# An LSTM with residual, solved by sweeps: Z from fp16 parts of x and Wx, loads on two queues, and another order at the end

## The chip, the cores and the metric

The kernel runs on the 8 cores of one Trainium2 chip, one batch element on each core, without exchange between them. The metric is the device time of the slowest core in microseconds. Each core has TensorE (PE, with weight loads shown as PEld), VectorE (DVE), ScalarE (ACT), GpSimd (POOL) and SyncE (SP), which here only issues loads and stores.

## The reference

```python
xW = jnp.einsum('ntd,dg->ntg', x, Wx) + b            # n=8, t=512, d=256, g=4*256
c0 = jnp.zeros_like(h0)
def step(carry, xw_t):
    prev_h, prev_c = carry
    a = xw_t + prev_h @ Wh
    i = sigmoid(a[:, :Hd]); f = sigmoid(a[:, Hd:2*Hd])
    o = sigmoid(a[:, 2*Hd:3*Hd]); g = tanh(a[:, 3*Hd:])
    next_c = f * prev_c + i * g
    next_h = o * jnp.tanh(next_c)
    return ((next_h, next_c), next_h)
# hs over the 512 steps, from h0; the result is x + hs
```

x is (8, 512, 256), h0 (8, 256), Wx and Wh (256, 1024), all fp32.

## The kernel before, in words

**Sweeps in place of steps.** The 512 steps are not run one after the other. The kernel guesses all h, computes all gates from the guess, runs c along time with one scan instruction, and gets all h anew: one *sweep*. There are SWEEPS = 13, m = 0 to 12. The gate inputs Z stay in PSUM (all eight banks) for the whole run, and after each sweep only the change of h since the sweep before (`delta`, fp16) is multiplied by Wh and added to Z. Z is held at a scale UP = 2^11.

**Tiling.** The hidden units are two blocks of 128 partitions (c = 0, 1) and time is two blocks of 256 columns (b = 0, 1). A *unit* is a pair (b, c); the order is (0,0), (0,1), (1,0), (1,1), and a unit in a sweep is a *turn*. For one turn ACT makes tanh of gate G (line 345, 256 columns) and the sigmoids of I, F, O at once (line 351, 768 columns); DVE makes i·g (`product`, 388), the scan (`cell`, 400), ACT tanh of c (361), DVE h (`H_int` 410 or `H` 414, 406) and `delta` (424 to 440). The scan of b = 1 starts from the end of b = 0.

**Windows.** After a sweep PE has two *windows*, one for each b (`pe_window`, 271): for k = 0 and then k = 1, eight matmuls of 128x256 with `delta[k]` and Wh in fp16 (`wh_round`). A window's k = 0 part waits for the delta of unit (b,0), its k = 1 part for that of (b,1). Gate G and O come first, since a bank's readiness is signalled behind O and behind F. `pe_low` (261) puts eight more matmuls at the head of a window in four of the sweeps: h times `wh_low`, what fp16 leaves of Wh (`low_H` in sweeps 5 and 6, `low_change` in 9 and 10). The last three sweeps (BY_TANH) make the sigmoids by tanh, with one more ACT operation (`forget`, 356). The first six (CHEAP) keep gates and h in 16 bits.

**Start.** SP issues, in this order, x(0), four pieces of Wx (256 KB each), x(1), two halves of Wh, h0 and b; ACT issues one load of b. PE clears PSUM, transposes x(0), and ACT copies it out (`xT`, 339). ACT and DVE write the bias into Z (334, 376), and PE adds x·Wx in fp32, line 740: 32 matmuls, which the trace shows as 64 records. Each unit's Z is followed by its first turn. x(1) is transposed between units (0,0) and (0,1). Unit (1,1) lies where the transposes were, so its banks are cleared and biased last. DVE makes `wh_round` (664), `wh_half` (680) and `wh_low` (444) in this time. GpSimd makes the identities and the values of h0.

**End.** PE sums for both c all that was sent (`pe_sum_sent`, 286: 12 matmuls of 512 columns each). DVE compares the last h with it (`error`, 462) and takes the maximum; PE forms sums of squares of Wh and of the last deltas (`pe_squares`, 296: 40 matmuls), which bound what was rounded. y is made on PE as x·1 + h·0.5 (`pe_y`, 309), copied by ACT (367) and stored in three pieces. A flag (`dve_flag`, 491) says whether all was within LIMIT; if not, a loop with fp32 matmuls repeats a sweep.

**Order.** Nothing is scheduled by a tool: each engine's list is written out, with semaphores between them, and an engine does its list in order. `turns` is the list of turns; ACT and DVE go through it with the next turn's gates and product ahead of the present turn's tanh and h.

## Time and profile before

| | |
|---|---|
| runs | 121.79, 122.14, 122.74 us; median 122.14 |
| profiled execution | 121.25 us, of which the span of the slowest core (core 5) is 119.5 us |
| spans of the cores | 118.5 to 119.5 us |
| busy | PE 77%, DVE 78%, ACT 70%, POOL 5% of the span |
| chain that ended last, by engine | DVE 38%, PE 31%, ACT 20% |
| chain, by line | cell 400: 15%; Z 740: 14%; Z 256: 8%; gates 351: 7% |

The span runs from the first instruction to the last; the rest of the time lies around it. No engine is full over the whole span, and the chain of waits changes its engine from stage to stage. So the busy shares of the whole say little, and the stages are read one by one: the start up to the last matmul of line 740, the sweeps, and the end from the last sweep on.

### The profile page before, as it was taken

The numbers are of one execution on the slowest core, as the hardware profiler recorded it, in microseconds if no ns is written. First come the engines' busy times: TensorE is split into PE (matmuls) and PEld (weight loads), VectorE is DVE, ScalarE is ACT, GpSimd is POOL, SyncE is SP. The second block draws the span as 40 slices with busy tenths as digits, with TensorE's granted clock in tenths as the row PEclk, the third lists the DMA queues.
The fourth block names the chain that finished last, engine by engine and source line by source line (L and its number), as shares of the span: only waits on it lengthen the run. The fifth ranks groups of instructions, "written<-read, shape, count | busy, mean of one in ns | idle before, by whom it ended". The sixth has DMA issues, their size and how long they took to land.

```text
span 119.5 us, 1825 instructions; the slowest of 8 cores (118.5 to 119.5 us)
## 1 busy us (share of the span) xinstructions
PE 92.1 (77%) x618; PEld 66.5 (56%) x618; DVE 93.3 (78%) x237; ACT 83.9 (70%) x186; POOL 6.0 (5%) x26
## 2 busy tenths in 40 slices
PE   5769999993986666776888975657998866799970
PEld 1357868872654343445666744334777644546960
DVE  0620336469899999999999999999999999918752
ACT  4270248556888888888889888866889999962040
POOL 6200370000000000000000000000000000000000
PEclk9999999999599999999999999995899999999998
DMA  2889200000000000000000000000000000000022
GB/s 77 190 205 331 78 0 0 5 0 0 0 5 0 0 0 0 5 0 0 0 0 0 0 5 0 0 0 3 0 0 5 0 0 0 3 0 0 5 88 88
DMA packets 3803, 3.27 MB, mean 27 GB/s; under 512 B 457, under 2 KB 3537, under 8 KB 3794
## 3 DMA queue, kind: packets, MB, share of 16 engines
q1 hardware_dynamic: 3778, 3.15, 8.9%
q8 instruction: 5, 0.08, 0.3%
q14 instruction: 4, 0.03, 0.1%
q10 hardware_dynamic: 16, 0.00, 0.0%
HBM read 2.63 MB, written 0.52 MB: 26 GB/s over the span
## 4 chain that ended last, share of the span: by engine, by line
DVE 38%; PE 31%; ACT 20%; issue 4%; DMA 4%; SPq 1%; DVEq 0%
DVE cell L400 15%; PE Z L740 14%; PE Z L256 8%; ACT gates L351 7%; DVE product L388 6%; ACT gates L345 5%; PE Z L291 4%; DMA wx<-Wx 4%; ACT gates L348 4%; DVE H L414 4%; DVE H_int L410 3%; DVE delta L439 2%; ACT tanh_cell L361 2%; PE Z L305 2%; ACT forget L356 2%
## 5 line engine op out<-in xcount | busy, mean ns | idle before, releaser
L256 PE MATMUL Z<-delta,wh_round 128*128 128x256 f16 x352 | 48.9, 286 | 18.2 <-DVE delta L426 7.3
L256 PEld LDWEIGHTS Z<-delta,wh_round 128*128 128x128 f16 x352 | 33.0, 101 | 32.8 <-DVE delta L426 11.8
L351 ACT ACTIVATE gates<-Z 128x768 f16<-128x768 f32 (+1 forms) x40 | 32.5, 812 | 4.0 <-PE Z L740 3.9
L345 ACT ACTIVATE gates<-Z 128x256 f32<-128x256 f32 (+1 forms) x52 | 19.9, 383 | 6.4 <-PE Z L256 5.5
L740 PE MATMUL Z<-xT,wx 128*128 128x256 f32 x64 | 17.4, 436 | 2.0 <-DMA wx<-Wx 2.0
L388 DVE TENSOR_TENSOR product<-gates 128x256 f16<-128x256 f16 (+1 forms) x40 | 13.6, 341 | 6.4 <-ACT gates L351 5.8
L740 PEld LDWEIGHTS Z<-xT,wx 128*128 128x128 f32 x64 | 14.0, 222 | 5.1 <-issue 2.7
L361 ACT ACTIVATE tanh_cell<-cell 128x256 f32<-128x256 f32 x28 | 11.7, 419 | 5.0 <-DVE cell L400 4.5
L400 DVE TENSOR_TENSOR_SCAN cell<-gates,cell,product 128x256 f32<-128x256 f16 (+1 forms) x20 | 14.9, 744 | 0.0
L400 DVE TENSOR_TENSOR_SCAN cell<-gates,product 128x256 f32<-128x256 f16 (+1 forms) x20 | 13.7, 682 | 0.0
L361 ACT ACTIVATE tanh<-cell 128x256 f16<-128x256 f32 x24 | 10.0, 415 | 2.7 <-DVE cell L400 2.0
L410 DVE SCALAR_TENSOR_TENSOR H_int<-gates,tanh 128x256 int16<-128x256 f16 x24 | 10.2, 423 | 1.0 <-ACT tanh L361 0.3
L348 ACT ACTIVATE gates<-Z 128x768 f32<-128x768 f32 x12 | 9.8, 813 | 0.0
L339 ACT ACTIVATE xT<-Z 128x512 f32<-128x512 f32 x2 | 1.2, 597 | 8.3 <-PE Z L249 8.3
L664 DVE TENSOR_SCALAR wh_round<-wh 128x2048 f16<-128x2048 f32 x1 | 1.2, 1226 | 7.0 <-DMA wh<-Wh 7.0
L406 DVE SCALAR_TENSOR_TENSOR H<-gates,tanh_cell 128x256 f32<-128x256 f32 x12 | 5.0, 417 | 2.2 <-ACT tanh_cell L361 2.2
L414 DVE SCALAR_TENSOR_TENSOR H<-gates,tanh_cell 128x256 f32<-128x256 f32 x16 | 6.7, 417 | 0.0
L256 PE MATMUL Z<-delta_last,wh_half 128*128 128x256 bf16 x32 | 4.2, 274 | 2.4 <-DVE delta_last L439 1.9
L291 PE MATMUL Z<-delta,one 128*128 128x512 f16 x22 | 5.1, 378 | 0.0
L384 DVE SCALAR_TENSOR_TENSOR product<-gates 128x256 f32<-128x256 f32 x12 | 5.0, 420 | 0.0
L356 ACT ACTIVATE forget<-gates 128x256 f32<-128x256 f32 x12 | 5.0, 417 | 0.0
L256 PEld LDWEIGHTS Z<-delta_last,wh_half 128*128 128x128 f16 x32 | 2.8, 97 | 3.8 <-DVE delta_last L439 2.7
(76 smaller groups left out, 90.2 us busy)
## 6 DMA issues: line engine op xcount, KB each, us to landing
wx<-Wx SPq DMA_DIRECT2D x4, 256.0 KB, 5.3
wh<-Wh SPq DMA_DIRECT2D x2, 512.0 KB, 7.7
x_rows<-x SPq DMA_DIRECT2D x2, 256.0 KB, 5.2
out<-y_rows SPq DMA_DIRECT2D x1, 256.0 KB, 2.2
out<-y_rows SPq DMA_DIRECT2D x2, 128.0 KB, 1.8
b_rows<-b ACTq DMA_DIRECT2D x1, 4.0 KB
h0T<-h SPq DMA_DIRECT2D x1, 1.0 KB, 8.0
b_flat<-b SPq DMA_DIRECT2D x1, 4.0 KB
```

Of the source, the lines that this page charges most:

```text
L256: mm = nc.tensor.matmul(z_of(b, target, g), gate_w(w, k, g, target), moved, start=False, stop=True, skip_group_check=True)
L291: mm = nc.tensor.matmul(SUM_BANK[c], (up_16 if m == SWEEPS - 2 else one_16)[:, :], sent(m, c, slice(2, LEN)), start=m == 0, stop=m == SWEE ...
L345: nc.scalar.activation(gate_of(tiles, b, c, G), z_of(b, c, G), ACT.Tanh, scale=DOWN).then_inc(s.gate_done[b][c], 1)
L348: nc.scalar.activation(gate_of(tiles, b, c, I, 3), z_of(b, c, I, 3), ACT.Tanh, scale=0.5 * DOWN).then_inc(s.gate_done[b][c], 1)
L351: nc.scalar.activation(gate_of(tiles, b, c, I, 3), z_of(b, c, I, 3), ACT.Sigmoid, scale=DOWN).then_inc(s.gate_done[b][c], 1)
L356: nc.scalar.activation(forget[c][:, span(b)], gate_of(gates, b, c, F), ACT.Copy, scale=0.5, bias=0.5).then_inc(s.forget_made[b][c], 1)
L361: nc.scalar.activation((tanh_16 if cheap else tanh_cell)[c][:, span(b)], cell[c][:, span(b)], ACT.Tanh, scale=0.5 if by_tanh else 1.0).the ...
L388: nc.vector.tensor_tensor(out=made, in0=gate_of(tiles, b, c, I), in1=gate_of(tiles, b, c, G), op=ALU.mult).then_inc(s.product_made[b][c], 1)
L400: nc.vector.tensor_tensor_scan(out=cell[c][:, t], data0=kept, data1=(product_16 if cheap else product)[c][:, t], initial=start, op0=ALU.mu ...
L410: nc.vector.scalar_tensor_tensor(out=H_int[:, m, c, own(b)], in0=gate_of(gates_16, b, c, O), scalar=H_UP * (FINE if m == CHEAP - 1 else 1. ...
L414: nc.vector.scalar_tensor_tensor(out=H_of(m, c, own(b)), in0=gate_of(gates, b, c, O), scalar=H_UP, in1=tanh_cell[c][:, span(b)], op0=ALU.mult,
L740: mm = nc.tensor.matmul(z_of(b, c, g), gate_w(wx, k, g, c), xT[b][:, k, :], start=False, stop=k == KD - 1, skip_group_check=True)
```

## The change

Line 740's fp32 matmuls go. x and Wx are each held as two fp16 parts, high and low, at scale 2^5 (so that Z's scale is 2^10 now, and the scale of h too). Z begins with high times high, eight fp16 matmuls a unit. The other three products are added to Z at the head of later windows (`REST`, `pe_rest_of_x`): high x with low Wx in sweeps 1 and 2, low x with high Wx in 3 and 4, low with low in 7 and 8, half the gates in each. `low_change` moves one sweep later.

The parts are made by ACT (`x_high`, a second copy out of PSUM) and DVE (`x_low`, `wx_high`, `wx_low`). ACT squares x, Wx and Wh with a running sum for the bounds in the flag, which replaces Wh's part of `pe_squares`. Half of Wx and half of Wh are issued from ACT's queue; `wh_round` is made in two halves, and with `wh_half` and `wh_low` stands further back in DVE's list.

At the end the sum of what was sent begins from `low_H`, with 8 matmuls for each c and not 12; `pe_squares` has 16 matmuls; y is made by DVE as `yT` = 2x + h and only turned by PE; `error` and its maximum are taken over both b at once; ACT copies y after its last tanh.

```diff
+REST = {1: (1, 0, (G, O)), 2: (1, 0, (I, F)), 3: (0, 1, (G, O)), 4: (0, 1, (I, F)), 7: (1, 1, (G, O)), 8: (1, 1, (I, F))}
-LOW_TO = 8
-LOW_SECOND = [9, 10]
+LOW_TO = 9
+LOW_SECOND = [10, 11]
...
+    def pe_rest_of_x(pe, b, m):
+
+        if m in REST:
+            wx_part, x_part, gs = REST[m]
+            for target in range(C):
+                pe.wait_ge(main.gate_done[b][target], 2 * (m + 1))
+                for g in gs:
+                    for k in range(KD):
+                        nc.tensor.matmul(z_of(b, target, g), gate_w(wx_parts[wx_part], k, g, target),
+                                         x_parts[x_part][b][:, k, :], start=False, stop=True, skip_group_check=True)
...
-        for m in range(SWEEPS - 1):
+        nc.tensor.matmul(SUM_BANK[c], up_16[:, :], low_H[:, c, 2:LEN], start=True, stop=False, skip_group_check=True)
+        for m in range(LOW_FROM + 1, SWEEPS - 1):
...
     def act_xT(act, b):
         act.wait_ge(xT_made, b + 1)
+        nc.scalar.activation(x_parts[0][b][:, :, :].rearrange("p k t -> p (k t)"), XT_BANK[b],
+                             ACT.Copy, scale=PART_UP).then_inc(x_high_made, 1)
...
+    def act_squares(act, n, of):
+
+        nc.scalar.activation(square_of[n][:, :], of, ACT.Square,
+                             accum_out=squares[:, 2 + n:3 + n]).then_inc(inputs_squared, 1)
...
+    def dve_wx_high(dve, c, k):
+        dve.wait_ge(wx_in[c], 16 * KD)
...
+    def dve_x_low(dve, b):
+
+        dve.wait_ge(xT_copied, b + 1)
+        dve.wait_ge(x_high_made, b + 1)
...
+    def dve_yT(dve, s, sweeps, b, c):
+
+        dve.wait_ge(s.H_made[b][c], sweeps)
+        dve.wait_ge(xT_copied, b + 1)
+        nc.vector.scalar_tensor_tensor(out=yT[c][:, span(b)], in0=xT[b][:, c, :], scalar=2.0 / UP,
+                                       in1=H_of(SWEEPS - 1, c, own(b)), op0=ALU.mult,
+                                       op1=ALU.add).then_inc(s.yT_made[b][c], 1)
...
             load_x(0)
-            for c in range(C):
-                load_wx(c)
+            load_wx(sp, 0, 0)
+            load_wx(sp, 1, 0)
             load_x(1)
-            for k in range(C):
-                sp.dma_start(wh[:, k, :], Wh[k * P:(k + 1) * P, :]).then_inc(wh_in, 16)
+            sp.dma_start(wh[:, 1, :], Wh[P:2 * P, :]).then_inc(wh_in[1], 16)
...
         def _(act):
             act.dma_start(b_rows[:, :], b_in_dram.rearrange("(r n) -> r n", n=P)).then_inc(b_in, 16)
+            load_wx(act, 0, 1)
 
             nc.scalar.activation(spare[:, :], nc.const_aps.tensor(0.0, [P, 1], F32), ACT.Sigmoid)
+            load_wx(act, 1, 1)
+            act.dma_start(wh[:, 0, :], Wh[0:P, :]).then_inc(wh_in[0], 16)
             act_xT(act, 0)
...
+                if following == turns[0]:
+                    act_xT(act, 1)
                 if following == turns[1]:
-                    act_start_z(act, *UNITS[-1], [O, F, I, G])
-                if now == (SWEEPS - 1, 1, 0):
-                    act_y(act, main, 0)
-            act_y(act, main, 1)
+                    act_start_z(act, *UNITS[-1], [O, G])
+                    act_wx_squares(act)
+                if following == turns[3]:
+                    act_x_squares(act, 1)
+                if following == turns[4]:
+                    act_wh_squares(act)
+            for b in range(BLOCKS):
+                act_y(act, main, b)
...
                 if now == turns[0]:
-                    dve.wait_ge(wh_round_made, 1)
+                    dve_wx_low(dve, 1)
+                if now == turns[1]:
+                    dve_start_z(dve, *UNITS[-1], [I, F])
+                    for k in range(C):
+                        dve_wh_round(dve, k)
+                if now == turns[3]:
+                    dve_x_low(dve, 1)
+                if now == turns[4]:
+                    for k in range(C):
+                        dve.wait_ge(wh_round_made[k], 1)
...
-                if now in turns[1:3]:
-                    dve_wh_low(dve, turns.index(now) - 1)
+                if now in turns[5:7]:
+                    dve_wh_low(dve, turns.index(now) - 5)
...
-            dve_error(dve, *turns[-1][1:])
+            dve_error(dve, 0)
+            dve_yT(dve, main, SWEEPS, *turns[-1][1:])
+            dve_error(dve, 1)
+            dve_worst_both(dve, 0)
             dve_squares(dve)
-            dve_worst(dve, main, SWEEPS, *turns[-1][1:])
-            dve_flag(dve, main, len(UNITS) + 2, len(UNITS) + 3 + C, LIMIT * H_UP)
+            dve_squares_weighed(dve)
+            dve_worst_both(dve, 1)
...
+            pe_sum_sent(pe, 0)
+            pe_y(pe, main, SWEEPS, 0, 0)
+            pe_sum_sent(pe, 1)
+            pe_y(pe, main, SWEEPS, 0, 1)
+            pe_squares(pe)
             for c in range(C):
-                pe_sum_sent(pe, c)
-            pe_squares(pe)
-            for b in range(BLOCKS):
-                pe_y(pe, main, SWEEPS, b)
+                pe_y(pe, main, SWEEPS, 1, c)
```

DVE's list from the bias of the first three units to the scan of unit (1,0) in the first sweep (the number at a name's end is c), before:

```order
L376 TENSOR_SCALAR Z<-zeros,bT 128x256 x6
L664 TENSOR_SCALAR wh_round<-wh 128x2048
L388 TENSOR_TENSOR product_16_0<-gates_16_0 128x256
L400 SCALAR_TENSOR_TENSOR cell0<-gates_16_0,product_16_0 128x256
L388 TENSOR_TENSOR product_16_1<-gates_16_1 128x256
L680 TENSOR_SCALAR wh_half<-wh_round 128x2048
L481 SCALAR_TENSOR_TENSOR worst_unit<-h0T 128x2
L410 SCALAR_TENSOR_TENSOR H_int<-gates_16_0,tanh_16_0 128x256
L400 SCALAR_TENSOR_TENSOR cell1<-gates_16_1,product_16_1 128x256
L424 CAST delta<-H_int 128x256
L388 TENSOR_TENSOR product_16_0<-gates_16_0 128x256
L444 SCALAR_TENSOR_TENSOR wh_low<-wh,wh_half 128x1024
```

The same piece now, behind the six biases:

```order
L510 SCALAR_TENSOR_TENSOR x_low0<-xT0,x_high0 128x512
L496 TENSOR_SCALAR wx_high<-wx 128x4x128 x4
L502 SCALAR_TENSOR_TENSOR wx_low<-wx,wx_high 128x1024
L439 TENSOR_TENSOR product_16_0<-gates_16_0 128x256
L451 SCALAR_TENSOR_TENSOR cell0<-gates_16_0,product_16_0 128x256
L439 TENSOR_TENSOR product_16_1<-gates_16_1 128x256
L502 SCALAR_TENSOR_TENSOR wx_low<-wx,wx_high 128x1024
L461 SCALAR_TENSOR_TENSOR H_int<-gates_16_0,tanh_16_0 128x256
L451 SCALAR_TENSOR_TENSOR cell1<-gates_16_1,product_16_1 128x256
L475 CAST delta<-H_int 128x256
L439 TENSOR_TENSOR product_16_0<-gates_16_0 128x256
L427 TENSOR_SCALAR Z<-zeros,bT 128x256 x2
```

The parts of x and Wx stand where `wh_round` and `wh_half` stood, two biases and (next row) the two halves of `wh_round` follow behind the product of unit (1,0), and `wh_half` and `wh_low` have left this piece for the second sweep.

ACT's list from the copy of x(0) to the gates of unit (1,0) in the first sweep, now; before, one copy of each x stood there, the copy of x(1) stood ahead of all gates, and there was no square:

```order
L369 ACTIVATE x_high0<-Z 128x512
L371 ACTIVATE xT0<-Z 128x512
L364 ACTIVATE Z<-zeros,bT 128x256 x6
L398 ACTIVATE square_of0,squares<-xT0 128x512
L377 ACTIVATE gates_16_0<-Z 128x256
L383 ACTIVATE gates_16_0<-Z 128x768
L369 ACTIVATE x_high1<-Z 128x512
L371 ACTIVATE xT1<-Z 128x512
L377 ACTIVATE gates_16_1<-Z 128x256
L383 ACTIVATE gates_16_1<-Z 128x768
L393 ACTIVATE tanh_16_0<-cell0 128x256
L364 ACTIVATE Z<-zeros,bT 128x256 x2
```

Behind the last row stand the square of Wx (128x2048) and then the gates of unit (1,0).

PE's list at the end, the sums of what was sent to the last products of y, before:

```order
L291 MATMUL Z<-delta,one 128x512 x11
L291 MATMUL Z<-delta_last,up 128x512
L305 MATMUL Z<-wh_round 128x128 x16
L305 MATMUL Z<-delta 128x128 x16
L305 MATMUL Z<-delta_last 128x128 x8
L312 MATMUL Z<-x_rows,ident 128x256 x2
L318 MATMUL Z<-half_ident,H 128x128 x4
```

and now (the first three rows of this come once for each c, with two products of y behind each):

```order
L326 MATMUL Z<-low_H,up 128x512
L328 MATMUL Z<-delta,one 128x512 x6
L328 MATMUL Z<-delta_last,up 128x512
L349 MATMUL Z<-half_ident,yT 128x128 x2
L340 MATMUL Z<-delta 128x128 x8
```

The sum has 8 matmuls for 12, no square of Wh stands behind it, and the fp32 products of x are gone.

## Rows read from the trace of the kernel before

**Rows 1.** The page: granted TensorE clock in 40 slices, tenths of full speed.

```profile
PEclk9999999999599999999999999995899999999998
```

**Rows 2.** The cores: span in us, mean granted TensorE clock.

```profile
core 4: 118.5 us, clock 0.995
...
core 5: 119.5 us, clock 0.968
```

**Rows 3.** Timeline of the start, line 740: start us, us, engine, operation, records, idle before.

```profile
7.03 6.56 PE L740 MATMUL Z<-xT,wx 128*128 128x256 f32 x16 [1.95 <-DMA wx<-Wx]
...
13.87 3.62 PE L740 MATMUL Z<-xT,wx 128*128 128x256 f32 x16
...
17.95 7.17 PE L740 MATMUL Z<-xT,wx 128*128 128x256 f32 x32
```

**Rows 4.** Line 523, the loads of x: issue durations, first and last start; landing after issue.

```profile
L523 SPq DMA_DIRECT2D x_rows<-x x2: 447/727/1007, 0.7 to 3.9; - x2
...
DMA to landing us min/median/max: 3.2/5.2/7.3
```

**Rows 5.** Timeline of the start, ACT, DVE and POOL.

```profile
5.12 0.60 ACT L339 ACTIVATE xT<-Z 128x512 f32<-128x512 f32 x1 [2.31 <-PE Z L249]
5.61 2.45 ACT L334 ACTIVATE Z<-zeros,bT 128x256 f32<-128x256 f32 x6
...
13.76 1.23 DVE L664 TENSOR_SCALAR wh_round<-wh 128x2048 f16<-128x2048 f32 x1 [7.05 <-DMA wh<-Wh]
...
17.23 0.20 POOL L606 TENSOR_TENSOR low_change<-h_twice,low_H 128x2 f16<-128x2 f32 x1
...
18.57 0.69 DVE L680 TENSOR_SCALAR wh_half<-wh_round 128x2048 f16<-128x2048 f16 x1
...
22.76 1.22 DVE L444 SCALAR_TENSOR_TENSOR wh_low<-wh,wh_half 128x1024 f16<-128x1024 f32 x1
...
26.21 1.22 DVE L444 SCALAR_TENSOR_TENSOR wh_low<-wh,wh_half 128x1024 f16<-128x1024 f32 x1
```

**Rows 6.** Timeline, ACT: gate G of unit (0,0) in sweeps 1, 3 and 12.

```profile
26.26 0.38 ACT L345 ACTIVATE gates<-Z 128x256 f16<-128x256 f32 x1
...
40.38 0.38 ACT L345 ACTIVATE gates<-Z 128x256 f16<-128x256 f32 x1 [0.22 <-PE Z L256]
...
100.58 0.38 ACT L345 ACTIVATE gates<-Z 128x256 f32<-128x256 f32 x1
```

**Rows 7.** Timeline, PE: windows near 30 us and of a low_H sweep.

```profile
30.11 4.60 PE L256 MATMUL Z<-delta,wh_round 128*128 128x256 f16 x24 [0.46 <-DVE delta L424]
...
59.94 1.04 PE L256 MATMUL Z<-low_H,wh_low 128*128 128x256 f16 x8
...
62.33 1.05 PE L256 MATMUL Z<-delta,wh_round 128*128 128x256 f16 x8 [0.47 <-DVE delta L429]
```

**Rows 8.** Timeline of the end.

```profile
103.97 0.68 DVE L400 TENSOR_TENSOR_SCAN cell<-forget,product 128x256 f32<-128x256 f32 x1
...
104.33 2.54 PE L291 MATMUL Z<-delta,one 128*128 128x512 f16 x11
...
105.71 0.82 ACT L348 ACTIVATE gates<-Z 128x768 f32<-128x768 f32 x1
...
107.19 0.42 DVE L465 SCALAR_TENSOR_TENSOR error<-H,Z 128x256 f32<-128x256 f32 x1 [2.54 <-PE Z L291]
107.53 0.42 DVE L384 SCALAR_TENSOR_TENSOR product<-gates 128x256 f32<-128x256 f32 x1
...
109.52 1.05 PE L305 MATMUL Z<-wh_round 128*128 128x128 f16 x16
...
113.80 0.66 ACT L367 ACTIVATE y_rows<-Z 128x256 f32<-128x256 f32 x2 [3.77 <-PE Z L318]
...
117.70 0.14 DVE L497 TENSOR_SCALAR again<-worst_all 1x1 int32<-1x1 f32 x1
```

More of the change, by code:

```diff
@@ L782, in _ @@
                             mm.then_inc(more.z_ready[b][c], 1)
-                for b in range(BLOCKS):
-                    pe_y(pe, more, 1, b)
+                for b, c in UNITS:
+                    pe_y(pe, more, 1, b, c)
                 pe_flag(pe, more)
```

169 lines of the change are left out of this document (108 added, 61 removed).

## The prediction

> **What bounds the kernel now.** I read the page first (busy shares, clock row), then the cores, then the timeline of the start, of two sweeps and of the end, and last the single lines whose durations I need. The page's clock row has a low slice near 30, one near 81 and a weaker one behind it [rows 1]. Core 5 is the slowest, about 1 us behind core 4, with the lower mean clock [rows 2]; the kernel's time is that of the slowest core, so such drops belong to it. The kernel has three stages with different limits.
>
> *Start.* Z = x·Wx is made in 32 fp32 matmuls (64 records, two to a matmul). The first eight take 6.56 us after a wait for Wx until 7.0, the next eight 3.62, the last sixteen 7.17 [rows 3]: the last ends at 25.1, and the gates of the second sweep follow at 26.26 [rows 6]. PE sets the end of this stage. DVE and ACT wait in it, and DVE converts Wh there, in gaps [rows 5].
>
> *Sweeps.* From 26.26 the chain goes round DVE, PE and ACT: the fourth sweep starts at 40.38, the last at 100.58 [rows 6]. PE idles before the window's last matmuls, even where eight more stand ahead of them: 0.47 us after a window with the low_H products, which took 1.04 [rows 7].
>
> *End.* PE becomes the bound again. The first error waits 2.54 us for the sums of what was sent, ACT waits 3.77 us for the first half of y before its last tanh, and the flag is made at 117.84 [rows 8].
>
> **The change, part by part.** The sum is against the profiled run, 121.25 us (span 119.5, 1.75 around it). The median of the runs is 122.14, that is 0.9 above it.
>
> *1. Z by fp16 first parts: the start.* A fp32 matmul costs 0.45 us at the later rate and 0.82 at the first [rows 3]; a fp16 one 0.13 [rows 7], and I take 0.21 at the early, half rate. So eight cost 1.7 us at most, and PE no longer sets the pace; the waits do. I write the new start out, with durations from the rows.
> - x(0) lands at 3.9 (0.7 plus 3.2) [rows 4], its transposes end at 5.1, where ACT begins now [rows 5]. ACT has two copies in place of one, 0.6 each, then 2.45 us of bias writes [rows 5] and a square of 0.6: free at 9.3.
> - DVE makes x_low (512 columns, 0.7 by the 1.22 for 1024) and two wx_high (0.43 each by the 1.23 for 2048 [rows 5]). Wx is there at 7.0 [rows 3]; first Z matmul at 8.0, first unit done at 9.8. It was 13.6.
> - Unit (0,1) stands on PE behind the transposes of x(1). x(1) landed at 3.9 + 7.3 = 11.2 [rows 4] and nobody waited for it. Now it is waited for. It is issued 1.3 us earlier, since two Wx loads leave SP's queue, but the same bytes stand ahead of it, and half of Wh, on ACT's queue, comes beside it. Bounds: 8.1 and 13.7 (the Wh landing ahead of wh_round [rows 5]); I take 11.5, nearest to the same transfer's row. The skill's page "DMA: Bandwidth & Descriptors", section "Issuing engines are not separate DMA queues", says that a second issuing engine saves only the issue time; by it x(1) would land at 11.2 or later, and the second queue would be worth nothing.
> - Transposes to 12.6, two ACT copies to 13.7, gates (0,1) to 15.3, tanh, two bias writes to 16.5, and then the square of all of Wx, 2048 columns. No row has that; 256 columns take 0.38 [rows 6] and 768 take 0.82 [rows 8], which extends to 1.9 us. Bounds 0.8 (a 768 row) and 3.8 (twice my line, for a sum that comes on top). ACT is free at 18.4.
> - Gates (1,0) to 19.5; DVE's product and two bias writes for unit (1,1) to 20.6; only then can PE make (1,1). wh_round in two halves, 1.3, to 21.9; H, scan and delta of the open units to 23.2; second sweep at about 23.7. Before: 26.26. **Gain 2.6.**
>
> *2. Cover lost: sweeps 2 and 3.* x_low(1) 0.7, wh_half 0.69 and both wh_low, 1.22 each, now stand between scans, and ACT squares all of Wh (1.9) ahead of a gate. Formerly wh_half and the first wh_low (22.76) lay under the Z matmuls, which ran to 25.1, and cost nothing; the second (26.21) was already behind their end [rows 5]. New on DVE: 0.7 + 0.7 + 1.2 = 2.6; ACT's 1.9 falls in one of the gaps that they make but not wholly; together 2.9. The second to the fourth sweep took 40.38 − 26.26 = 14.1 [rows 6] and takes 17.0. **Loss 2.9.** Bounds 1.3 (ACT's and half of DVE's hidden) and 4.5 (nothing hidden). So the fourth sweep starts near 40.7, 0.3 later than before, although Z's matmuls, 17.4 us of PE before [rows 3], cost at most 7 now. h0 does not decide: GpSimd's last start value stood ready at 17.43 [rows 5], its load is issued no later than before, and the first window begins after 20.
>
> *3. The other three combinations.* Eight fp16 matmuls a window (1.04 with the latency) in sweeps 1 to 4, 7 and 8, where PE had nothing extra. The rows of the low_H windows show the same eight in the same place, with 0.47 us of idle left [rows 7]. Cost 0, covered by DVE's chain. At half clock a window of 24 is 24 × 0.21 = 5.1 us against half a sweep, (100.58 − 40.38) / 18 = 3.3 [rows 6], and the cover is gone. low_change moves one sweep later, beside the sweeps with forget on ACT: 0.1.
>
> *4. The end.* Before, 117.84 − 100.58 = 17.3 us from the last sweep's first gate to the flag [rows 6, 8]. Twelve matmuls of 512 columns took 2.6 us a sum [rows 8]; eight take 1.7. The squares go from 40 matmuls to 16: the 1.05 row of sixteen [rows 8] stays, the rest goes. y needs half the matmuls and no fp32 product with x. So PE's tail is 1.7 + 1.7 + 1.0 + some 0.5 for y, from 104.5 to 109.4. Who is late then? DVE. From the scan at 103.97 [rows 8], an operation every 0.34 (107.19 to 107.53 [rows 8]) and a scan every 0.66: product, yT, H, scan to 106.8; product, yT, H (behind tanh) to 107.9; scan to 108.6; tanh; H to 109.5. ACT's gates (1,1) end at 106.5 [rows 8] and don't hold it. Then error 0.7, yT 0.4, error 0.6, reduction 0.7, squares 0.6, reduction 0.7: 113.1, and 1.1 us as before from the row maximum to the flag: 114.2 to 114.5. That is 13.8 instead of 17.3. **Gain 3.4**; bounds 2.4 (each 512-column DVE operation twice the 256 one, and a wait for y's columns) and 3.9. y itself is on its way at 112, ahead of the flag.
>
> Sum: −2.6 + 2.9 + 0.1 − 3.4 = −3.0. From 121.25 that is 118.2; from the median, **119.1 us**.
>
> **Rivals.**
> *A. The start is worth 1 to 3 us more.* x(1) lands at 9.5 and ACT's squares are as short as 0.8. For it: x(1) is issued earlier, and DMA share was not full all the time. Against: the same bytes and partners. Gates (0,1) 1.5 earlier, Wx square 1.1 shorter, cover partly back: some 2 us, 117.0.
> *B. The clock stays low in the start and the DMA order hurts x(1).* PE is idle for some 4 us between (1,0) and (1,1), and its rate was half at the start until it had worked through most of eight fp32 matmuls [rows 3]; the fp16 ones are a quarter of that work. Unit (1,0), the first windows and x(1) at 12.5 would each add 0.3 to 1: 1.5 in all, 120.6. The skill's page "TensorE: Matmul & The Clock Gate", Part 1, says that the throttled state is the default and activity releases it, which speaks for this case; its price here is what this paragraph works out.
> *C. Slower: half rate through the REST windows.* Granted clock 0.5 beside matmuls of 0.2 is in the trace (24 in 4.60 us from 30.1 [rows 7], the '5' of the clock row [rows 1]). If it holds from sweep 1 on, each window of 24 matmuls is 5.1 instead of 3.3: 1.8 us each. Two give 122.7 (the gain gone and more), from three on, 124.5, it is slower by over 1%; the four of sweeps 1 and 2 give 119.1 + 7.2 = 126.3. Against: PE would then be busy without a gap, and after the slice near 30 the clock row is back at 9 [rows 1].
> *D. It doesn't end after one pass.* The flag's test has new terms and sums. If it fails, the loop with fp32 matmuls runs once: 4 units × 4 gates × 4 matmuls × 0.45 = 29 us. The tolerance is relative to the same scale, and nothing in the new sums is larger: small.
>
> **How the numbers follow.** Forecast 0.50, A 0.20, B 0.21, C 0.06, D 0.03. The likeliest gives 119.1. The range: A's far end (start −2.1) is 117.0; B's far end 120.6, with its unknown terms 121.0; C and D stay out. What a measurement can tell from no change is 1%, 1.2 us: faster means below 120.9. The forecast, A and all but a third of B are there: 0.50 + 0.20 + 0.14, less 0.03 for the bounds of the forecast's own terms, 0.81. Within 1%: 0.11. Slower: C, D and less: 0.08.
>
> **What would show it.** First Z matmul near 8.0; then PE idle until x(1) lands near 11.5, and its transposes ended by that DMA; a Wx square near 1.9 us just before the gates of (1,0); a gap on PE between (1,0) and (1,1) near 4 us; second sweep's first gate near 23.7, fourth's near 40.7; 60.2 us from the fourth sweep to the last as before, with PE idle before the k = 1 matmuls; DVE without waits over 1 us after 107; last gate to flag 13.8. Wrong would be: the fourth sweep below 39 (cover was not lost) or above 42; windows of 5 us; sums still waited for by the first error.

## The result, and the profile after

| | before | change |
|---|---|---|
| median of 5 runs | 122.14 us (121.74 to 122.74) | 120.8 us (119.91 to 121.2) |
| ratio | | 0.9895, 95% interval 0.9855 to 0.9936 |
| profiled execution | 121.25 us | 120.2 us |
| spans of the cores | 118.5 to 119.5 us | 116.2 to 118.4 us |

The change gains 1.3 us, and the forecast was a gain of 3.0. In the profiled execution the cores 0 to 3 were on a disturbed die, so I read core 5 of the other die beside core 2, the slowest. The cores view of the change answers to [rows 2]:

```profile
core 2: 118.4 us, clock 0.963
...
core 5: 116.2 us, clock 0.985
```

The start of the change on core 5, timeline, answers to [rows 3, 5] (start us, us, engine, line, operation, tiles, records, idle before with its releaser):

```profile
8.94 1.87 PE L854 MATMUL Z<-x_high,wx_high 128*128 128x256 f16 x8 [3.86 <-DVE wx_high L496]
...
11.40 0.76 DVE L496 TENSOR_SCALAR wx_high<-wx 128x512 f16<-128x512 f32 x2 [2.56 <-DMA wx<-Wx]
...
11.92 1.09 PE L267 MATMUL Z<-ident,x_rows 128*128 128x128 f32 x4 [1.11 <-DMA x_rows<-x]
...
16.57 1.90 ACT L398 ACTIVATE square_of<-wx 128x2048 bf16<-128x2048 f32 x1
...
18.37 0.19 ACT L398 ACTIVATION_READ_ACCUMULATOR square_of<-wx 128x1 f32 x1
18.46 0.37 ACT L377 ACTIVATE gates<-Z 128x256 f16<-128x256 f32 x1
...
20.78 1.87 PE L854 MATMUL Z<-x_high,wx_high 128*128 128x256 f16 x8 [3.29 <-DVE Z L427]
...
24.60 0.39 ACT L377 ACTIVATE gates<-Z 128x256 f16<-128x256 f32 x1 [0.19 <-PE Z L274]
```

PE is idle most of this time, and each unit's eight matmuls still take 1.87 us. Later eight take 1.05 (below), so this is the lower of the two rates, 1.2 GHz, and on this core it holds up to unit (1,1). Unit (1,1) had it on all eight cores; on core 0 the rate had risen for unit (1,0) (1.05) and fallen again. The loads of x, on core 2 and on core 5, answer to [rows 4]:

```profile
L621 SPq DMA_DIRECT2D x_rows<-x x2: 448/535/622, 0.7 to 2.6; - x2
DMA to landing us min/median/max: 3.4/6.9/10.4
```

```profile
L621 SPq DMA_DIRECT2D x_rows<-x x2: 448/526/605, 0.7 to 2.6; - x2
DMA to landing us min/median/max: 3.1/6.2/9.2
```

x(1) is issued at 2.6, 1.3 us earlier than before, and lands at 13.0 and 11.8, later than the 11.2 of before (over the eight cores 11.7 to 13.5, before 11.0 to 11.5). The end on core 5 answers to [rows 8]:

```profile
101.40 0.39 ACT L377 ACTIVATE gates<-Z 128x256 f32<-128x256 f32 x1
...
105.37 1.46 PE L328 MATMUL Z<-delta,one 128*128 128x512 f16 x6
...
110.05 0.68 DVE L551 SCALAR_TENSOR_TENSOR error<-H,Z 128x512 f32<-128x512 f32 x1
...
113.52 0.16 DVE L586 TENSOR_REDUCE worst_row<-worst_unit 128x1 f32<-128x10 f32 x1
...
114.45 0.14 DVE L590 TENSOR_SCALAR again<-worst_all 1x1 int32<-1x1 f32 x1
```

DVE goes from operation to operation with no wait for the sums.

Because single cores differ by up to 2 us, I compare stages by the median over the eight cores of one profiled execution each. The borders are the starts of gate G of unit (0,0) in the second, fourth and last sweep [rows 6], the end of the flag, and the end of the span. "The gate" below is the first of them, the start of the second sweep. Total is the median of the runs.

| us | 2nd sweep's gate | 2nd to 4th | 4th to last | last to flag | flag to span's end | total |
|---|---|---|---|---|---|---|
| before | 25.9 | 13.8 | 60.1 | 17.3 | 1.6 | 122.1 |
| change | 25.3 | 16.6 | 60.2 | 13.2 | 1.6 | 120.8 |
| e1 Wx square to 8th sweep | 24.7 | 16.7 | 62.1 | 13.2 | 1.6 | 120.6 |
| e11 Wh on SP | 24.8 | 16.7 | 60.1 | 13.2 | 1.7 | 119.8 |
| e2 one queue | 24.3 | 16.7 | 60.1 | 13.2 | 1.7 | 118.8 |
| e3 PE filled | 24.5 | 16.6 | 60.1 | 13.2 | **4.7** | 121.8 |
| e4 old start, new end | 25.9 | 15.8 | 60.1 | 13.3 | **4.8** | 122.6 |
| e8 e4 with waits | 26.6 | 16.2 | 61.5 | 13.3 | 1.7 | 121.6 |
| e10 change, longer code | 25.6 | 16.6 | 60.2 | 13.2 | **4.5** | 123.5 |
| e5 e2 and filled | 22.5 | 16.6 | 60.1 | 13.2 | 1.7 | 117.9 |
| e12 e5, Wx square shifted | 21.2 | 16.7 | 60.1 | 13.2 | 1.7 | 116.1 |
| e9 and Wh square at the end | 21.2 | 15.2 | 60.1 | 13.2 | 1.7 | 114.0 |
| e13 e9, wh_low later | 21.3 | 13.0 | 62.4 | 13.2 | 1.7 | 114.1 |
| e14 e9, x(1) square at the end | 20.7 | 15.3 | 60.2 | 13.4 | 1.7 | 114.0 |

The kernel before had medians of 121.8 to 121.9 beside the experiments. The change by stages is −0.6 + 2.8 + 0.1 − 4.1 = −1.8 (−1.7 before rounding). The first differs most from the forecast (−2.6); the end gave 0.7 more than its 3.4. On cores 4 to 7 alone the gate moved from 25.8 to 24.8, and the other stages are within 0.1 of the table. The total gained less than the stages, 1.3, since it goes by the slowest core: that lies 1.5 us behind the median core in the change (median of its executions) and 0.8 in the kernel before.

The start can be split further, since from unit (0,1) on the cores of one kernel differ less than in x(1)'s landing. Medians over the eight cores; the forecast's row is its own list of times:

| us | x(1) lands | unit (0,1) starts on PE | from there to unit (1,1) | from there to the gate |
|---|---|---|---|---|
| forecast | 11.5 | 12.6 | 8.0 | 3.1 |
| change | 12.6 | 13.6 | 8.0 | 4.0 |
| e1 | 13.1 | 14.1 | 6.8 | 3.9 |
| e11 | 11.7 | 12.7 | 8.0 | 4.0 |
| e2 | 11.3 | 12.3 | 8.0 | 4.0 |
| e3 | 13.0 | 13.5 | 7.5 | 3.3 |
| e5 | 11.2 | 11.9 | 7.5 | 3.0 |
| e12 | 11.4 | 12.3 | 5.9 | 3.1 |

### The profile page after: what moved, and what is told of

It reads as the page before. It is cut to its first block, busy times and chain, and to the rows that moved or that the text cites. A ratio compares the mean times of both kernels' runs of the same rounds, so it can differ in the third digit from the quotient of the medians.

```text
span 118.4 us, 1913 instructions; the slowest of 8 cores (116.2 to 118.4 us)
## 1 busy us (share of the span) xinstructions
PE 88.8 (75%) x641; PEld 65.1 (55%) x642; DVE 99.4 (84%) x248; ACT 89.4 (76%) x194; POOL 4.7 (4%) x29
## 3 DMA queue, kind: packets, MB, share of 16 engines
q10 hardware_dynamic: 1216, 1.05, 3.2%
## 4 chain that ended last, share of the span: by engine, by line
DVE 43%; ACT 23%; PE 16%; DMA 9%; issue 6%; SPq 1%; DVEq 0%
DVE cell L451 16%; PE Z L274 11%; DMA x_rows<-x 9%; DVE product L439 6%; ACT gates L383 6%; DVE H L465 5%; ACT gates L377 4%; ACT gates L380 4%; ACT square_of L398 3%; DVE delta L490 3%; PE Z L854 3%; DVE H_int L461 3%; ACT tanh_cell L393 2%; ACT forget L388 2%; DVE delta L477 1%
## 5 line engine op out<-in xcount | busy, mean ns | idle before, releaser
L274 PEld LDWEIGHTS Z<-delta,wh_round 128*128 128x128 f16 x352 | 34.3, 103 | 25.6 <-DVE delta L490 7.6
L451 DVE TENSOR_TENSOR_SCAN cell<-gates,cell,product 128x256 f32<-128x256 f16 (+1 forms) x20 | 14.9, 746 | 0.0
L393 ACT ACTIVATE tanh_cell<-cell 128x256 f32<-128x256 f32 x28 | 11.7, 418 | 3.3 <-DVE cell L451 2.9
L854 PE MATMUL Z<-x_high,wx_high 128*128 128x256 f16 x32 | 7.5, 415 | 6.8 <-DVE wx_high L496 3.5
L854 PEld LDWEIGHTS Z<-x_high,wx_high 128*128 128x128 f16 x32 | 4.3, 141 | 10.0 <-issue 8.5
L274 PE MATMUL Z<-low_change,wh_low 128*128 128x256 f16 x32 | 5.0, 309 | 0.0
L490 DVE TENSOR_TENSOR delta<-H 128x256 f16<-128x256 f32 x12 | 4.8, 400 | 0.0
L258 PE MATMUL Z<-nothing 1*128 1x512 bf16 x8 | 3.8, 622 | 1.3 <-POOL nothing L659 1.3
L287 PE MATMUL Z<-x_high,wx_low 128*128 128x256 f16 x32 | 4.7, 297 | 0.0
## 6 DMA issues: line engine op xcount, KB each, us to landing
wh<-Wh ACTq DMA_DIRECT2D x1, 512.0 KB, 10.5
```

Source lines behind the costliest of these rows:

```text
L274: mm = nc.tensor.matmul(z_of(b, target, g), gate_w(w, k, g, target), moved, start=False, stop=True, skip_group_check=True)
L393: nc.scalar.activation((tanh_16 if cheap else tanh_cell)[c][:, span(b)], cell[c][:, span(b)], ACT.Tanh, scale=0.5 if by_tanh else 1.0).the ...
L451: nc.vector.tensor_tensor_scan(out=cell[c][:, t], data0=kept, data1=(product_16 if cheap else product)[c][:, t], initial=start, op0=ALU.mu ...
L490: nc.vector.tensor_tensor(out=sent(m, c, t), in0=H_of(m, c, t), in1=H_of(m - 1, c, t), op=ALU.subtract).then_inc(done, 1)
L854: mm = nc.tensor.matmul(z_of(b, c, g), gate_w(wx_parts[0], k, g, c), x_parts[0][b][:, k, :], start=False, stop=True, skip_group_check=True)
```

## The experiments

**e1 and e2: which wait holds the start.** e1 moves one call on ACT:

```diff
                 if following == turns[1]:
                     act_start_z(act, *UNITS[-1], [O, G])
-                    act_wx_squares(act)
+                if following == turns[29]:
+                    act_wx_squares(act)
```

> The change with one edit: ScalarE's Square over Wx (1.90 us and 0.19 us for its accumulator) is taken from ahead of the gates of unit (1,0) of the first sweep and put behind the gates of the second unit of the eighth sweep. Theory S (the Wx square stands on the path of the start): the gates of (1,0) start 2.0 us earlier, TensorE makes unit (1,1) 2.0 us earlier, and the second sweep's first gate comes at 22.7 on core 5 instead of 24.6; what of the 2.1 us comes back in the eighth sweep is between 0 and 2.1, I take 1.2, so the total is 0.7 us below the change (120.1). Rival Q (the late landings of x(1) and Wx set the start): the second sweep's gate moves by under 0.5 us and the total is 0 to 1.5 us above the change. Rival K (the half rate on TensorE sets it): the gate moves by under 1 us, since TensorE's products at half rate are then what is waited for.

The gate came 0.6 us earlier and not 2.0. But x(1) landed 0.5 us later in this execution; from unit (0,1) to the gate the edit gained 1.3 us. Total 120.55, ratio to before 0.990 (0.986 to 0.993), no gain over the change that is clear of the noise: by the stages the same Square costs more where it went. Core 4, timeline of the eighth sweep:

```profile
69.06 0.39 ACT L377 ACTIVATE gates<-Z 128x256 f32<-128x256 f32 x1
70.62 1.89 ACT L398 ACTIVATE square_of<-wx 128x2048 bf16<-128x2048 f32 x1
72.42 0.19 ACT L398 ACTIVATION_READ_ACCUMULATOR square_of<-wx 128x1 f32 x1
72.51 0.36 ACT L377 ACTIVATE gates<-Z 128x256 f32<-128x256 f32 x1
```

These are the gates of two units that follow one another, 3.45 us apart; before and behind them in this sweep the step is 1.3 or 2.0. The stage from the fourth to the last sweep is 1.9 us longer.

e2 gives SP the whole list of before, Wx in four, x(1), Wh in two:

```diff
-            load_wx(act, 0, 1)
-            load_wx(act, 1, 1)
-            act.dma_start(wh[:, 0, :], Wh[0:P, :]).then_inc(wh_in[0], 16)
```

> The change with the loads put back on SyncE's queue alone, in the order of the kernel before (x(0), Wx for c = 0 in two, Wx for c = 1 in two, x(1), Wh in two); nothing else differs. Theory Q (the half of Wh and of Wx on ScalarE's queue delays what the start waits for): Wx for c = 0 is whole at 6.9 and not at 8.1, x(1) lands at 11.2 and not at 11.8 to 13.5, so on core 5 the second sweep's gate comes 0.6 to 1.0 us earlier (24.6 to 23.8) and on core 2 up to 1.8 us earlier (26.0 to 24.2), and the total is 1.0 us below the change (119.8). Rival S (ScalarE's Wx square sets the start): the square waits for the gates and not for a landing, so with the same chain behind x(1) the gate still moves with x(1), but Wx for c = 1 whole at 9.9 and not 11.4 gives nothing more; total 0.5 below. Rival N (the queues make no difference): the gate within 0.3 us and the total within 0.3 of the change.

118.84, ratio 0.977 (0.971 to 0.983), 2.0 us below the change. Theory Q holds, and with twice the gain that it had put. Core 5, its loads of x and its first Z matmuls:

```profile
L621 SPq DMA_DIRECT2D x_rows<-x x2: 442/557/672, 0.7 to 3.9; - x2
DMA to landing us min/median/max: 3.4/5.4/7.4
```

```profile
8.08 1.87 PE L853 MATMUL Z<-x_high,wx_high 128*128 128x256 f16 x8 [2.80 <-DVE wx_high L496]
...
14.81 1.05 PE L853 MATMUL Z<-x_high,wx_high 128*128 128x256 f16 x8
...
20.26 1.87 PE L853 MATMUL Z<-x_high,wx_high 128*128 128x256 f16 x8 [4.41 <-DVE Z L427]
```

x(1) is issued 1.3 us later than in the change and lands at 11.3; the first unit starts 0.9 earlier. Behind unit (0,1) nothing changed, 12.0 us to the gate in both, so the gain is the landing's. The stages give 1.0 of the 2.0 us (all of it at the gate). The spans of all the executions place most of the rest: the median core of the profiled execution of the change had 116.9 us and those of the other four 117.2 to 117.9, where e2's four have 115.3 to 116.1. So between median cores 1.5 us are typical, and 0.5 are left for the slowest core's distance. The rows also show the rate on this core rise for unit (1,0) and fall again behind 4.41 us of idleness. Here the profile has a record of it (window, busy us of each engine, then granted clock, DMA share, GB/s), and so ties the 1.87 us to the granted clock of 0.50:

```profile
20.00:24.00 4.00, 3.74 (x18) 2.63 (x19) 3.40 (x9) 2.11 (x5) 0.00 (x0) 0.50 0.00 0
```

**e11: which of the loads.** Only Wh's first half goes back to SP, behind x(1).

> The change with one load moved: the first half of Wh from ScalarE's queue to SyncE's, behind x(1); Wx stays on two queues. Theory Q1 (the half of Wh on ScalarE's queue is what runs beside x(1) and delays it): x(1) lands at 11.2 as with one queue and not at 11.8 to 13.5, second sweep's gate 0.8 to 1.0 earlier than the change's, total as e2_one_queue: 118.8 to 119.3. Rival Q2 (the two pieces of Wx on ScalarE's queue do it by themselves, since the piece of c = 0 shares its time with that of c = 1): Wx for c = 0 is whole at 8.1 still, x(1) at 11.2 to 11.8, total 120.0 to 120.8.

119.75, ratio 0.982 (0.977 to 0.986), half way between the change and e2: the half of Wh and the two pieces of Wx each cost about 1 us of the total on the second queue. Of x(1)'s landing the first cost 0.9 us and the second 0.4.

**e3 and e5: TensorE's rate.** Products of zeros are added to Z where PE would stand idle. e3 adds them to the change; e5 has them with one queue, and so e2 is what it is compared with. e5 also leaves out waits on `gate_done` that are already met, to keep PE's program short; the first one left out stands behind the gate.

```diff
+    def pe_fill(pe, b, c, started, count):
+        pe.wait_ge(quiet_made, 1)
+        pe.wait_ge(z_started[b][c], started)
+        for _ in range(count):
+            nc.tensor.matmul(z_of(b, c, O, 2), quiet[:, 0:P], quiet[:, :], start=False, stop=True,
+                             skip_group_check=True)
```

> The change with added products of zeros on TensorE in the idle stretches of its start: 10 of 128x256 ahead of unit (0,0), 6 behind it, 14 ahead of unit (1,1); they add zero to Z and change no result. Theory K (the clock stays at 1.2 GHz because TensorE stands idle between its short fp16 units, and that costs the start): the clock rises to 2.4 GHz near 10 to 13 as in the kernel before, units of eight products take 0.95 us and not 1.9, and the second sweep's first gate comes 1.5 us earlier (24.6 to 23.1 on core 5); total 1.3 us below the change. Rival S (ScalarE's order sets the start): the clock rises just as early but only unit (1,1) and the window of the first sweep stand on the path, so the gate moves by 0.9 us at most. Rival L: the clock does not rise in the start whatever is added; the gate is at the same place or up to 0.5 us later.

> One queue as in e2_one_queue (118.84), and added products of zeros of 128x512 on TensorE in the start: 3 ahead of unit (0,0), 3 behind it, 6 ahead of unit (1,1), with TensorE's repeated waits on gate_done left out so that its program has about the length of the change's. Theory K (what is left of the start's loss is the half rate): the clock rises at 10 to 13 and stays, the second sweep's first gate comes at 23.0 (24.3 in e2), and the total is 1.2 us below e2: 117.6. Rival S (ScalarE's Wx square between the gates of (0,1) and of (1,0) bounds the start, whatever TensorE's rate): the gate at 23.9 to 24.3, the total within 0.5 of e2. Rival C (code): the branch over the loop at the end of TensorE's program takes 3.6 us as in e3_pe_filled and e4_new_end_alone and the total is 2 us above e2: 121.

In e3 the gate moved by 0.9 and the total was 121.77, no better than before: the span ended 3.1 us later behind the same flag (below). e5 had 117.85, ratio 0.969 (0.962 to 0.977), its gate 1.8 before e2's, more than the 1.3 expected; 0.4 of it is an earlier unit (0,1). Core 4 of e5:

```profile
8.69 1.91 PE L873 MATMUL Z<-x_high,wx_high 128*128 128x256 f16 x8
...
11.88 1.04 PE L873 MATMUL Z<-x_high,wx_high 128*128 128x256 f16 x8
...
15.12 1.92 ACT L414 ACTIVATE square_of<-wx 128x2048 bf16<-128x2048 f32 x1
...
19.36 1.03 PE L873 MATMUL Z<-x_high,wx_high 128*128 128x256 f16 x8 [2.55 <-DVE Z L443]
...
22.37 0.36 ACT L393 ACTIVATE gates<-Z 128x256 f16<-128x256 f32 x1
```

From unit (1,1) to the gate it is 3.0 us at the full rate and 3.8 in the change (20.78 to 24.60). Over all cores: unit (0,1) took 1.86 to 1.92 us on each of the 16 cores of the change and of e2, and 1.03 or 1.04 on all eight of e3 and seven of e5 (1.18 on the other). Unit (1,1) ran at the full rate on none of the 16, on four cores of e3 and on six of e5. Where it did, the stretch from unit (0,1) to the gate took 10.5 or 10.6 us; in the change and e2 it took 11.5 to 12.0.

**e4, e8, e10: the new end alone, and the length of the code.** e4 puts the start of before under the new end.

> The new end on the start of the kernel before: Z from x and Wx in fp32 by TensorE, all loads on SyncE's queue, wh_round, wh_half and wh_low where they were, no parts and no products of parts; of the squares of the inputs only that of Wh is kept (on ScalarE behind the first unit of the second sweep), and y, the sums and the flag are the changed ones. My forecast's end term: last gate to flag 17.3 before, 13.8 forecast, 13.15 in the change. Theory E (the gain of the change is its end, and its start and second to fourth sweep give nothing): the second sweep's gate at 26.0 as before, last gate near 99.8 plus what the Wh square of 2.1 us on ScalarE leaves (0 to 1), last gate to flag 13.2; total 122.14 - 4.1 + 0.5 = 118.5, faster than the change by 2.3. Rival F (the end is worth less where it is put behind the old start, or the old start only looked cheap because it left the later sweeps a head start): 120.5 to 121.

122.58, slower than before (1.008, 1.004 to 1.011). The end was worth its 4.0 us (17.3 to 13.3), the Wh square took 2.1 back in the second to fourth sweep, and from the flag to the span's end it took 4.8 us and not 1.6. PE's sequencer has a long branch there, over the loop that isn't entered. The line of that branch (two executions, minimum, median and maximum in ns), in the change on core 2, in e3 and in e4 on core 4:

```profile
L879 PEldq COMPARE_BRANCH  x2: 173/260/347, 116.8 to 117.6; - x2
```

```profile
L892 PEldq COMPARE_BRANCH  x2: 178/1882/3586, 114.4 to 115.2; - x2
```

```profile
L859 PEldq COMPARE_BRANCH  x2: 173/1920/3668, 115.1 to 115.8; - x2
```

e8 lengthens e4's program by waits that are always met; e10 lengthens the change's by waits inside the loop, so that nothing that runs differs:

```diff
             with pe.While(lambda: flag(pe)):
                 pe.sem_inc(flag_read, 1)
+                for _ in range(96):
+                    pe.wait_ge(nothing_made, 1)
```

> e4_new_end_alone with 96 further waits on a semaphore that is already up, in front of the waits on delta on TensorE, which lengthen TensorE's program from 101,760 to 107,904 bytes (the kernel before has 107,328, the change 110,272) and do nothing else. Theory C (e4 lost 3.2 us at its end because the branch over the loop lands in a part of TensorE's program that isn't loaded yet): that branch takes 0.34 us and not 3.6, the last flag is where it was in e4 or up to 0.5 later, and the total is 119.4 to 119.9. Rival W (something else at the end, such as the output's landing, holds the end up): branch and total stay (122.6), or the waits cost time of their own.

> The change itself with 96 waits added on TensorE inside the loop that is never entered: nothing that runs is different, TensorE's program grows from 110,272 to 113,344 bytes and the branch over the loop reaches farther. Theory C (the 3.2 us at the end of e3_pe_filled and e4_new_end_alone come from where the branch lands, not from what they run): the branch takes 3.6 us and not 0.34, the span ends 3.2 us later behind the same flag, total 120.8 + 3.2 = 124.0. Rival W (those kernels lost it by something that they ran): total 120.8.

e10: 123.53, ratio 1.012 (1.007 to 1.017), 2.7 us above the change. e8: 121.61 (0.999, 0.995 to 1.003); its branch is short again, but its stages up to the flag are 2.6 us longer than e4's, 1.8 of it in the sweeps, where the waits stand; I had put that at 0 to 0.5. e10 has no such side. The branch in e10 on core 2 and in e8 on core 4:

```profile
L879 PEldq COMPARE_BRANCH  x2: 173/1775/3377, 117.5 to 118.3; - x2
```

```profile
L861 PEldq COMPARE_BRANCH  x2: 178/310/442, 118.4 to 119.2; - x2
```

So the length of the program alone, with the same work run, decides over 3 us. PE's programs of 107,328, 107,904, 110,272 and 110,720 bytes had the short branch, those of 101,760, 113,344 and 114,304 the long one. The DMA view shows what the long one waits for. Behind the start of the second branch, the queues that carry instructions moved nothing up to the span's end on any core of a kernel with the short branch. On all eight cores of e3, e4 and e10 they moved three packets within the branch. e10, core 2, from 118.3 to 121.7 us (queue, packets, MB, share of 16 engines):

```profile
q8 instruction: 1, 0.02, 1.8%
q14 instruction: 2, 0.02, 1.5%
```

The Trainium skill, page "Runtime: NRT & Kernel Launch", section "Instruction fetch mechanics", says that a taken branch whose target isn't in the pages at hand waits for a fetch of its page; the trace agrees, and the stage from the flag to the span's end is 2.9 to 3.2 us longer for it.

**e6, e7: GpSimd as a helper.** e6 gives it wx_low, x_low(1), wh_half and wh_low; e7 the four squares.

> One queue as in e2_one_queue, and VectorE's wx_low (2 of 1.22 us), x_low of block 1, wh_half and wh_low (2 of 1.22) go to GpSimd, as a product by the scale and a subtraction each. Theory D (the second to fourth sweep is 2.9 us longer than before because VectorE does these among its units): second to fourth sweep shrinks from 16.6 by 1.2 to 2.0 (ScalarE's squares keep the rest), the start gains 0.2 to 0.5 from wx_low, total 1.5 below e2: 117.3. Rival P (GpSimd working beside VectorE slows VectorE's own instructions by as much as it takes over): total within 0.5 of e2 or above. Rival A (ScalarE's Square of x(1) and of Wh alone make the longer sweeps): second to fourth sweep stays at 16.0 to 16.6, total within 0.5 of e2.

> One queue as in e2_one_queue, and the four squares of the inputs go from ScalarE (2 of 0.8 us, 2 of 2.1 us) to GpSimd, as a product and a chain of sums by halves. Theory S (each Square on ScalarE stands on the path for nearly its length): second sweep's first gate 1.0 to 1.9 us earlier than e2's 24.3, second to fourth sweep 1.6 to 2.0 shorter than 16.6, total 3.0 below e2: 115.8. Rival D (VectorE's added work is what lengthens the sweeps, and the squares only fill ScalarE's waits there): the gate 1 us earlier, second to fourth sweep unchanged, total 1 below e2. Rival P (GpSimd beside VectorE slows VectorE): VectorE's scans and products come out longer than 0.69 and 0.29 us while GpSimd works, total between e2 and 2 above.

129.35 (1.061, 1.053 to 1.069) and 134.2 (1.101, 1.092 to 1.110). Rival P's sign, and far more than it said. By stages as in the table, e6 has the gate at 26.5, the second to fourth sweep 23.6 and the rest as e2; e7 has the gate at 23.2, 1.1 us before e2's, but 31.0 for the second to fourth sweep and 61.8 from there to the last. VectorE between 20 and 45 us, lines view by form (busy us, mean ns), e2 and then e6, and GpSimd in e6, core 4:

```profile
L461 DVE SCALAR_TENSOR_TENSOR H_int<-gates,tanh 128x256 int16<-128x256 f16 x12 | 5.1, 422 | 0.4
L451 DVE TENSOR_TENSOR_SCAN cell<-gates,cell,product 128x256 f32<-128x256 f16 x6 | 4.5, 744 | 0.0
```

```profile
L455 DVE TENSOR_TENSOR_SCAN cell<-gates,cell,product 128x256 f32<-128x256 f16 x4 | 5.6, 1406 | 0.0
...
L465 DVE SCALAR_TENSOR_TENSOR H_int<-gates,tanh 128x256 int16<-128x256 f16 x8 | 5.0, 629 | 0.3
...
L530 POOL TENSOR_SCALAR pool_scaled<-wx 128x1024 f32<-128x1024 f32 x2 | 5.9, 2936 | 0.2
```

The same scan takes 1.41 us in the mean beside GpSimd and 0.74 alone. The mean hides single ones; e6's timeline on core 4 has both kinds:

```profile
24.50 0.74 DVE L455 TENSOR_TENSOR_SCAN cell<-gates,cell,product 128x256 f32<-128x256 f16 x1
...
26.11 2.12 POOL L533 TENSOR_TENSOR wx_low<-pool_scaled,wx_high 128x1024 f16<-128x1024 f32 x1
26.17 2.61 DVE L455 TENSOR_TENSOR_SCAN cell<-gates,cell,product 128x256 f32<-128x256 f16 x1
```

The second scan begins just behind a GpSimd operation of 2.12 us and ends 0.55 us behind it, as if it stood still meanwhile. The Trainium skill, page "SBUF — State Buffer", section "Who interferes with whom", says that the port pair which VectorE shares with GpSimd is under an exclusive lock; this row agrees. Besides, GpSimd needs 2.9 us for one of the two steps of a wx_low for which VectorE has 1.22. How the 10.5 us share out between slower VectorE operations and late results is not measured.

**e12, e9: the squares where ScalarE has time.** e12 puts the Wx square behind the gates of (1,0) and the tanh of (0,1); e9 also puts the Wh square between ACT's copies of y.

```diff
+                if following == turns[2]:
+                    act_wx_squares(act)
...
-                if following == turns[4]:
-                    act_wh_squares(act)
-            for b in range(BLOCKS):
-                act_y(act, main, b)
+            act_y(act, main, 0)
+            act_wh_squares(act)
+            act_y(act, main, 1)
```

> e5_one_queue_filled with only the Wx square moved, behind the gates of unit (1,0) and the tanh of (0,1) in the start. Theory S (it stood on the path of the start for its whole 2.1 us, and TensorE's rate no longer hides it): the second sweep's gate at 21.1, total 1.5 below e5: 116.3. Rival V (behind it VectorE's wx_low of the second half and its z-bias and wh_round are what is late next): the gate at 22.0 to 22.6, total within 0.5 of e5.

> e5_one_queue_filled (117.85) with ScalarE's Square over Wx moved behind the gates of unit (1,0) and the tanh of (0,1), and its Square over Wh moved to the end, between the copies of y of block 0 and of block 1. Theory A (in the sweeps ScalarE and VectorE both have no time to spare, in the stretch behind the gates of (1,0) and in the end ScalarE has): second sweep's gate 1.2 to 1.8 earlier than e5's 22.6, that is 21.1; second to fourth sweep 1.5 shorter than 16.7, that is 15.2; last gate to flag unchanged at 13.2; total 117.85 - 1.5 - 1.5 = 114.9. Rival D (VectorE's added work alone bounds the second to fourth sweep): 16.4 to 16.7 there, total 116.2. Rival Y (the Wh square in the end holds the copies of y up): last gate to flag stays but the span ends 0.5 us later behind it.

116.07 (0.952, 0.948 to 0.956) and **113.99 (0.936, 0.933 to 0.940)**, the lowest median of all. The gate moved by 1.3, the second to fourth sweep by 1.4, the end by nothing. Before its second copy of y ACT waited in the change, core 4:

```profile
112.07 0.66 ACT L418 ACTIVATE y_rows<-Z 128x256 f32<-128x256 f32 x2 [1.57 <-PE Z L349]
```

In e9's end, core 4, the Square lies there:

```profile
105.84 1.91 ACT L414 ACTIVATE square_of<-wh 128x2048 bf16<-128x2048 f32 x1
...
107.64 0.20 ACT L414 ACTIVATION_READ_ACCUMULATOR square_of<-wh 128x1 f32 x1
107.73 0.66 ACT L434 ACTIVATE y_rows<-Z 128x256 f32<-128x256 f32 x2
...
108.32 0.17 DVE L584 TENSOR_TENSOR worst_unit<-squares,squares_weights 128x6 f32<-128x6 f32 x1
```

**e13, e14: what is left of the longer sweeps.**

> e9_squares_moved_both (113.99) with wh_half, the square of h0 and wh_low on VectorE moved from the first units of the second sweep (turns 4 to 6) to those of the fourth (turns 12 to 14). Theory D (these 3.1 us of VectorE hold up the second to fourth sweep by what it is still longer than before, 15.2 against 13.8, and VectorE has no more time to spare in one sweep than in another): second to fourth sweep 13.9, fourth to sixth 12.7 + 1.3 = 14.0, total within 0.3 of e9. Rival T (the cost depends on the place, since the second sweep has a slow TensorE unit to cover it): second to fourth 13.9, fourth to sixth 15.5, total 1.2 above e9. Rival X (ScalarE's Square of x(1) makes the stretch longer): second to fourth stays at 15.0 to 15.2 and the total is above e9 by what the later place costs.

> e9_squares_moved_both (113.99) with ScalarE's Square of x(1) (0.62 us and 0.19) moved from the start to the end, ahead of the Wh square there. Theory X: the second sweep's gate or the second to fourth sweep gets 0.6 to 0.8 us shorter, the end grows by 0 to 0.4, total 113.4. Rival D (VectorE is what is late there): both stretches stay as they are within 0.2, and the total is between 113.9 and 114.4.

e13: 114.11 (0.937, 0.930 to 0.943). The second to fourth sweep shrank by 2.2 to 13.0, below before's 13.8, and the fourth to sixth grew by 2.2 (12.6 to 14.9). Theory D in kind, with a larger amount than its 1.3: 3.1 us of VectorE cost 2.2 in either place. e14: 114.01 (0.934, 0.929 to 0.940), nothing: the start gained 0.5, the end lost 0.2, the sweeps stayed; its total falls within e9's runs. Rival D had that total (113.9 to 114.4).

## Why the prediction missed

*1. The start, gain 2.6: wrong, it was 0.6.* This is the step that failed, by 2.0 us, in two terms: x(1)'s landing, about 1.0 us, and the half rate behind it, about 0.8. Another 0.3 is that the forecast counted from core 5 of before (26.26), where the median core has 25.9.
- x(1) was put at 11.5, by the row of before, as if a second queue only changed the time of issue. It landed at 11.8 on core 5 and 13.0 on core 2, and Wx's first half was ready 0.9 us late (first Z matmul 8.94, forecast 8.0). ACT's queue had pieces that nobody needed yet beside the ones that were waited for. e2 gives the price: 1.0 us at the gate, 2.0 in the total. The Trainium skill's page "DMA: Bandwidth & Descriptors", section "Issuing engines are not separate DMA queues", by which I made the second queue worth nothing, says that it saves only the time of issue. The trace agrees on the issue, 1.3 us earlier; measured, the queue was worth less than nothing.
- I priced the half rate (1.87 measured, 1.7 forecast) and then called it covered. Up to the start of unit (1,1) core 5 follows the forecast within 0.2 (20.78 against 20.6; the first unit's 0.9 went into the wait for x(1)); from there PE is on the path, and 3.8 us go by instead of 3.1 (4.0 on the median core). The profile's clock row gives no warning, since it stands at 9 in these slices; only the durations of the matmuls show the rate. e5 against e2: 1.5 us from unit (0,1) to the gate, 1.0 in the total.
- Right in it: the Wx square, 1.90 and 0.19, from 16.57 to 18.56 (forecast 16.5 to 18.4), and PE's gap before (1,1), 3.3 (near 4). e1's gate seemed to say that the square costs only 0.6. Counted from unit (0,1), so that the landing of x(1) drops out, it cost 1.3 there and 1.5 with the rate mended (e12 against e5), of its 2.1. The forecast had it on the path, rightly.

*2. Cover lost, 2.9: the sum right, 2.8, its shares not.* The forecast had 2.6 for DVE and 0.3 for ACT's square. The runs give 1.4 for the Wh square (e9; 2.1 in e4), 2.2 for wh_half and both wh_low (e13), of which before had already paid some 0.8 (13.8 against 13.0), so 1.4 too; and nothing that shows for the square of x(1) in these sweeps (e14). That the sum came out is partly luck. For DVE's 3.1 us the place didn't matter within the sweeps: they cost 2.2 in either.

*3. REST for nothing: right at the full rate.* The fourth to the last sweep took 60.2 against 60.1, with four of the six REST sweeps in it; no run takes REST alone out. That the low-with-low and low_change moves cost 0.1 can't be told from 0.

*4. The end, gain 3.4: right in kind, small in size.* It gave 4.1 (17.3 to 13.2, forecast 13.8). The 0.6 lies in DVE's list, which I had written with small gaps: row maximum to the flag's end is 1.1 as said, but that maximum started 113.52 − 101.40 = 12.1 us behind the last gate and not 12.7.

*The rivals.* B named both mechanisms, the idle PE at half rate and x(1) late, and worked out 120.6; 120.8 was measured. The mechanisms are right, the nearness is partly luck: the start fell short by 2.0 us and not 1.5, and the end gave 0.7 more. It had 0.21 where the forecast had 0.50, although the rows of before showed the low rate lasting through eight fp32 matmuls, and a second reader of the same DMA engines was in the diff. D didn't happen. C didn't in the profiled execution of the change (second to fourth sweep 16.6 to 16.8 on all cores), but on single cores of its variants it did: that stretch took 18.0 to 18.2 and not 16.6 on one core each of e2 and e11 and on three each of e10 and e12. On core 0 of e12 the windows there ran at half rate, 8 matmuls in 1.89 us from 30.13, and the granted clock was 0.50:

```profile
30.00:34.00 4.00, 3.87 (x19) 2.67 (x20) 3.90 (x10) 2.97 (x7) 0.00 (x0) 0.50 0.00 0
```

So a core that drops to the lower rate among the REST windows pays 1.5 us, less than C's 1.8 a window; and the total goes by the slowest core.

*Left open:* why x(1)'s landing spreads over 1.8 us between the cores of the change, and why some cores of one program get the full rate in the start, or lose it in the sweeps, and others don't.

## What to carry to other kernels

A load on a second queue is not free: it takes its share from the load that is waited for, so put behind the awaited ones whatever isn't needed yet. Where an edit takes TensorE from busy to mostly idle, price what it still does at the low rate, look at matmul durations and not at the clock row, and ask which of its pieces comes last on the path. Work taken off one engine and put where the next has little slack is mostly paid for there (1.4 to 2.1 of a square's 2.1 us, 2.2 of VectorE's 3.1); first look for a place where that engine waits (moving two squares there gained 1.3 us at the gate and 1.4 in the sweeps), and read the span behind the last result too: a change in program length alone moved it by 3 us.
